# Message loops of a graph network: half of the one-hots on ScalarE, block numbers loaded in twos

### What is the reference?

```python
def _mlp(x, w1, b1, w2, b2):
    return jax.nn.relu(x @ w1 + b1) @ w2 + b2
...
for w1, b1, w2, b2 in [(m0w1, m0b1, m0w2, m0b2), (m1w1, m1b1, m1w2, m1b2)]:
    h_src, h_dst = (node_emb[src], node_emb[dst])
    m_fwd = _mlp(jnp.concatenate([h_src, edge_emb, h_dst], axis=-1), w1, b1, w2, b2)
    m_bwd = _mlp(jnp.concatenate([h_dst, edge_emb, h_src], axis=-1), w1, b1, w2, b2)
    new_emb = node_emb + jax.ops.segment_sum(m_fwd, dst, num_segments=num_nodes) + jax.ops.segment_sum(m_bwd, src, num_segments=num_nodes)
    node_emb = _mlp(new_emb, aw1, ab1, aw2, ab2)
```

### What does the change do?

In the message loops VectorE makes only the first one-hot of a pair. ScalarE makes the second: the square of (target minus column) into a scratch tile, then relu(1 - square), two pairs ahead. TensorE waits for both. The sixteen block numbers of an iteration are no longer loaded into registers at its start; VectorE loads two at the head of each pair's `add`, TensorE two behind each pair's `local_part`, for the next pair. ScalarE's wait at the head of a pair asks for one more pair of `sums` than before.

```diff
+        dst_sq = take(2 * P).rearrange("p (n f) -> p n f", n=2)
...
+                def square(i, n):
+                    act.activation(dst_sq[:, n % 2, :], iota128[:, :], ACT.Square, scale=-1.0,
+                                   bias=dloc[:, bass.ds(i * BODY + (2 * n + 1), 1)]).then_inc(L.squares, 1)
+
+                def hot(n, count):
+                    act.wait_ge(L.squares, count + 1)
+                    act.activation(onehot[:, n % 4, 1, :], dst_sq[:, n % 2, :], ACT.Relu, scale=-1.0,
+                                   bias=ones[:, 0:1]).then_inc(L.onehot_act, 1)
+
+                square(0, 0)
+                square(0, 1)
+                hot(0, 0)
+                hot(1, 1)
                 turned_out(0, 0)
                 with act.Fori(0, ITERS) as i:
                     for n in range(PAIRS):
-
-                        act.wait_ge(L.mm, START + i * PAIRS + (n - 2))
+                        act.wait_ge(L.mm, START + i * PAIRS + (n - 1))
                         turned_out(n + 1, i * PAIRS + (n + 1))
                         if n:
                             relu(i, n - 1)
+                        square(i, n + 2)
+                        hot(n + 2, i * PAIRS + (n + 2))
                     relu(i, PAIRS - 1)
...
                 def hot(i, n):
-                    for k in range(2):
-                        last = dve.tensor_scalar(onehot[:, n % 4, k, :], iota128[:, :],
-                                                 dloc[:, bass.ds(i * BODY + (2 * n + k), 1)], None, ALU.is_equal)
-                    last.then_inc(L.onehot, 1)
+                    dve.tensor_scalar(onehot[:, n % 4, 0, :], iota128[:, :],
+                                      dloc[:, bass.ds(i * BODY + 2 * n, 1)], None, ALU.is_equal).then_inc(L.onehot, 1)
...
-                def add(i, n, blks):
+                def add(i, n):
+                    blks = nc.values_load_multi_w_load_instructions(
+                        blkrow[0:1, bass.ds(i * BODY + 2 * n, 2)], engines=DVE_ENGINE, min_val=0, max_val=NB - 1,
+                        skip_runtime_bounds_check_because="a chunk's block is a count of at most NB - 1 blocks")[1]
                     dve.wait_ge(L.mm, START + i * PAIRS + (n + 1))
...
+            def pair_blocks(i, n):
+                return nc.values_load_multi_w_load_instructions(
+                    blkrow[0:1, bass.ds(i * BODY + 2 * n, 2)], engines=PE_ENGINE, min_val=0, max_val=NB - 1,
+                    skip_runtime_bounds_check_because="a chunk's block is a count of at most NB - 1 blocks")[1]
...
                     pe.wait_ge(L.onehot, count + 1)
+                    pe.wait_ge(L.onehot_act, count + 1)
...
                 with pe.Fori(0, ITERS) as i:
-                    blks = block_numbers(i)
+                    blks = pair_blocks(i, 0)
                     for n in range(PAIRS):
                         turned(n + 1, i * PAIRS + (n + 1))
                         local_part(i, n, blks)
+                        if n < PAIRS - 1:
+                            blks = pair_blocks(i, n + 1)
                         if n:
-                            sums(i, n - 1, blks)
-                    sums(i, PAIRS - 1, blks)
+                            sums(i, n - 1)
+                    sums(i, PAIRS - 1)
```

More of the change, by code:

```diff
@@ L71 @@
 ACCW = D + TYPES
-ARENA = 39100
+ARENA = 39360
 GROUPS = -(-NB // 4)
@@ L449, in __init__ @@
                 self.onehot = sem(f"m{m}_onehot")
+                self.onehot_act, self.squares = sem(f"m{m}_onehot_act"), sem(f"m{m}_squares")
                 self.turned = sem(f"m{m}_turned")
@@ L1398, in total @@
                                       ALU.add).then_inc(L.summed, 1)
-                def add(i, n, blks):
+                def add(i, n):
+                    blks = nc.values_load_multi_w_load_instructions(
+                        blkrow[0:1, bass.ds(i * BODY + 2 * n, 2)], engines=DVE_ENGINE, min_val=0, max_val=NB - 1,
+                        skip_runtime_bounds_check_because="a chunk's block is a count of at most NB - 1 blocks")[1]
                     dve.wait_ge(L.mm, START + i * PAIRS + (n + 1))
                     for k in range(2):
-                        add_chunk(L.added, i * BODY + (2 * n + k), blks[2 * n + k], D,
+                        add_chunk(L.added, i * BODY + (2 * n + k), blks[k], D,
                                   sum_ps[n % 2][:, k * D:(k + 1) * D])
@@ L1422, in message @@
                         if n:
-                            add(i, n - 1, blks)
+                            add(i, n - 1)
                         if n == 4:
                             list_half(gring, srcidx, 0, i * BODY + BODY, L.idx_ready)
-                    add(i, PAIRS - 1, blks)
+                    add(i, PAIRS - 1)
                     list_half(gring, srcidx, 1, i * BODY + (BODY + HALF), L.idx_ready)
@@ L1882, in local_part, with sums @@
                                              ot_bf[:, n % 4, k * P:(k + 1) * P],
-                                             piece[:, bass.ds(blks[2 * n + k], 1), :].rearrange("p a f -> p (a f)"),
+                                             piece[:, bass.ds(blks[k], 1), :].rearrange("p a f -> p (a f)"),
                                              start=at == 0, stop=at == 2)
                     last.then_inc(L.pre, 1)
-                def sums(i, n, blks):
+                def sums(i, n):
                     pe.wait_ge(L.relu, START + i * PAIRS + (n + 1))
```

### What does the profiler show before the change?

The page is one execution under the profiler, slowest core; times in us unless marked ns, Lnnn a source line. Parts: engine busy times, 40 slices in busy tenths (PEclk is TensorE's granted clock), DMA queues, the critical chain, the costliest instruction groups (busy, mean ns, idle before and its releaser), DMA issues.

```text
span 4880.4 us, 87232 instructions
## 1 busy us (share of the span) xinstructions
PE 3554.8 (73%) x19274; PEld 2837.3 (58%) x19275; DVE 2621.6 (54%) x8615; ACT 1167.5 (24%) x2765; POOL 3029.4 (62%) x3120
## 2 busy tenths in 40 slices
PE   6986665888889999677777686777668844442877
PEld 4765554777768888545554664555456533331775
DVE  6333335665515555577777447777744144445355
ACT  2321110000011111333333663333356300001411
POOL 0157777777717777277777546777657777773720
PEclk9999895555555555688888898888889655555997
DMA  9234333222311111467777656777765211113983
GB/s 296 64 105 133 130 124 80 52 53 53 50 28 50 52 53 52 53 171 187 189 186 169 169 132 179 188 190 189 174 164 140 83 53 52 52 53 36 400 277 98
DMA packets 599153, 605.04 MB, mean 124 GB/s; under 512 B 119729, under 2 KB 492954, under 8 KB 598953
## 3 DMA queue, kind: packets, MB, share of 16 engines
q0 software_dynamic: 138432, 353.24, 27.3%
q1 hardware_dynamic: 460650, 250.91, 19.4%
HBM read 401.59 MB, written 202.32 MB: 124 GB/s over the span
## 4 chain that ended last, share of the span: by engine, by line
PE 32%; issue 17%; POOL 17%; DVE 14%; DMA 12%; DVEq 5%; ACT 2%; POOLq 0%; ACTq 0%; SPq 0%
PE psum L1861 10%; POOL records L755 7%; POOL arena L761 5%; DMA arena<-table_y,gather_index_ring 4%; DVE arena L1300 3%; PE psum L1853 3%; DMA arena<-src_local_by_group 3%; POOL arena L822 2%; DVEq L1303 2%; PE psum L1857 2%; DVE arena L1396 2%; DVE arena L1383 2%; DMA arena<-backward_messages,run_of_lane 2%; PE psum L2022 2%; PE psum L1835 2%
## 5 line engine op out<-in xcount | busy, mean ns | idle before, releaser
L761 POOL DMA_INDIRECT arena<-table_uw,gather_index_ring x864 | 875.4, 1013 | 489.3 <-issue 237.5
L1861 PE MATMUL psum<-arena 128*128 128x128 f32 x2592 | 925.6, 478 | 292.9 <-DMA arena<-table_y,gather_index_ring 274.7
L1300 DVE TENSOR_TENSOR arena<-arena,psum 128x128 f32 (+1 forms) x2412 | 691.6, 287 | 779.2 <-PE psum L1861 487.0
L1861 PEld LDWEIGHTS psum<-arena 128*128 128x128 f32 x2592 | 671.0, 329 | 351.2 <-DVE arena L1300 271.2
L761 POOL DMA_INDIRECT arena<-table_h,gather_index_ring x432 | 408.4, 945 | 240.6 <-issue 112.5
L761 POOL DMA_INDIRECT arena<-x_in_rows,gather_index_ring x432 | 425.4, 985 | 139.2 <-issue 115.1
L755 POOL DMA_INDIRECT records<-arena,sort_index_ring x392 | 381.8, 974 | 199.6 <-issue 118.5
L761 POOL DMA_INDIRECT arena<-table_y,gather_index_ring x432 | 409.5, 948 | 131.7 <-issue 100.3
L1891 PE MATMUL psum<-arena 128*128 128x128 f32 x1728 | 332.1, 319 | 176.4 <-ACT arena L1009 159.0
L1881 PE MATMUL psum<-arena 128*128 x2592 | 455.1, 317 | 0.0
L1891 PEld LDWEIGHTS psum<-arena 128*128 128x128 f32 x1728 | 247.1, 206 | 270.7 <-DVE arena L1300 234.6
(11 more groups left out here) (290 smaller groups left out, 5937.9 us busy)
## 6 DMA issues: line engine op xcount, KB each, us to landing
backward_messages<-arena SPq DMA_DIRECT2D x108, 516.0 KB
arena<-records SPq DMA_DIRECT2D x108, 512.0 KB
arena<-src_local_by_group SPq DMA_DIRECT2D x126, 256.0 KB, 8.4
source_rows<-arena SPq DMA_DIRECT2D x1, 27648.0 KB
arena<-source_rows SPq DMA_DIRECT2D x54, 512.0 KB, 4.6
arena<-table_uw,gather_index_ring POOLq DMA_INDIRECT x864
arena<-ea_in_rows SPq DMA_DIRECT2D x98, 128.0 KB, 2.2
table_y<-arena SPq DMA_DIRECT2D x25, 384.0 KB, 3.1
```

The source lines that it names most:

```text
L761: pool.indirect_dma_start(out=gat_sb[:, n, k, 0:wide], out_offset=None, in_=rows, in_offset=bass.IndirectOffsetOnAxis(ap=gring[:, 2 * n + ...
L1300: dve.tensor_tensor(slot, slot, ps, ALU.add).then_inc(p_added, 1)
L1861: last = pe.matmul(sum_ps[n % 2][:, k * 256:k * 256 + D], onehot[:, n % 4, k, :], gat_sb[:, n, k, 0:D], start=True, stop=True)
```

### How fast was the old version?

| | |
|---|---|
| median of 3 runs | 4915.79 us (4912.67 to 4920.4) |
| the profiled execution | 4882.18 us, span 4880.4 us |
| first and last transpose of the message loops (L1873) | 2079.2 and 3570.2 us |
| 2200 to 2600 us, busy: PE, DVE, ACT, POOL | 295.54, 313.06, 131.59, 289.87 us |
| the same stretch: granted TensorE clock, DMA share | 0.86, 0.72 |

### What did the forecast say?

VectorE's chain was taken to bound the message loops, with GpSimd the limit afterwards at 2.65 us a pair: 0.15 us times 432 pairs, 65 us off, gives 4851 us, 8 times in 10 between 4822 and 4905.

### Did it help?

The kernel now needs 0.61% less time.

The changed kernel takes 4885.65 us, the median of 15 runs (4862.97 to 4892.76), against 4914.52 us for the kernel before in 15 runs: 0.9939 of it, with a 95% interval of 0.9921 to 0.9957.

A forecast was written before the change was run, and what follows sets the result against it.

The forecast's parts named there:

- VectorE's chain sets the pace: Message loops: VectorE and its chain set 2.80 us a pair; after the change GpSimd limits at 2.65 us with jitter.
- VectorE's need of 2.40 to 2.55 us: Message loops: VectorE's time a pair after saving about 0.24 us by the one-hot and up to 0.19 by the load.
- GpSimd's floor of 2.60 us a pair: Message loops: GpSimd's own need for gathers and their issue, 1.30 us a gather, 0.20 us a pair below VectorE's pace.
- The turn's load goes and its spread copies are hidden: Iteration's turn: the 1.49 us load of sixteen numbers becomes 0.19 us loads behind the half total, saving up to 0.19 us a pair.
- The argument from eighty matmuls of the last pass: TensorE, last pass: eighty matmuls ran without a gap despite a load of eight numbers ahead of every eight, so loads can hide.
- The one-hot is worth about 0.24 us of VectorE a pair: Message loops: of the 0.49 us for a pair's two one-hots, moving one off VectorE saves about 0.24 us.
- ScalarE's square and relu, 0.26 us each: ScalarE, message loops: two added instructions of 128 columns, with waits 0.7 us, taking it from 1.0 to 1.7 us a pair.
- the slower case: ScalarE's square and one-hot come late for the transposes: 3.0 us a pair, about 5000 us; chance of slower 0.15.
- this ring: Message loops: transposes, copy, relu, square, second one-hot, next transposes; estimated at 2.4 to 2.5 us, fitting with little slack.

The follow-up runs named there:

- second profile of before: The kernel before, unchanged, profiled once more: 4898.23 us in its profiled execution, iterations of 22.72 and 22.60 us.

### Why the direction was right and the size was not

**The main cause of the measured 29 us.** The change takes 1.5 to 1.7 us out of every iteration's turn and 0.1 to 0.2 us out of most pairs of VectorE's work, but VectorE then waits for gathers that have not landed, 25.2 us in 400 where it was 3.9. The turn is what carries the gain: with only the block numbers loaded in twos the kernel took 4880.62 us (0.9951 of before), with only the one-hot moved 4895.69 (0.9984). The gathers are late mainly because GpSimd gets its list of rows for the next iteration only at VectorE's pair 4. With the two halves of that list handed over behind pairs 2 and 6, and nothing else altered, the changed kernel took 4815.19 us (0.9821 of before), the waits for gathers fell to 0.9 us in 400, and the change was worth 73 us against the kernel before with the same early lists (4888.12 us).

**The step that failed: VectorE's chain sets the pace, so a quicker VectorE makes GpSimd the limit, 2.65 us a pair.** It took GpSimd's waiting behind VectorE's total (28.3 us in 400) for lost time that ends by itself when VectorE's work shrinks. The profile named the total, but the gather buffer that GpSimd needed next had been free for about 11 us by then. What GpSimd waited for, once an iteration, was the copy of the gather list that stands behind the total in VectorE's program. With the lists earlier, the idle time before an iteration's first gather went from 1.55 us to 0.30 (means, its usual pause of 0.30 included). So there was a loop: the list handed over at pair 4, six gathers one after the other, the landing of pair 2's (5.75 us behind issue on average), pair 2's half total, and on to pair 4 and the next list. In the trace of the changed kernel its parts (means over all iterations but the first and the last two of each loop) are 13.16 us from an iteration's first gather to pair 2's half total, 8.09 to the next list and 0.98 to the next first gather, 22.23 us in all; in the second profile of before they are 13.53, 8.20 and 0.98. The six gathers take 7.6 us and the landing most of the rest of the 13.16, so quicker work of VectorE could not shorten this part further. Measured: 2.78 us a pair, and not 2.65.

**VectorE's need of 2.40 to 2.55 us, and GpSimd's floor of 2.60 us a pair: the floor is borne out once the lists come early, the need only in so far as it is no more than that.** The changed kernel then ran at 2.60 us a pair, with GpSimd never idle beyond its usual pause, so VectorE needs at most as much; its need by itself was not measured. The kernel before with the same early lists stayed at 22.3 to 22.4 us an iteration, or 2.79 us a pair (4888.12 us).

**The turn's load goes and its spread copies are hidden: right in effect, mis-sized in price.** A load of two numbers takes VectorE's queue 0.53 us, not 0.19. It is hidden under the 0.69 us half total while VectorE is busy, and shows 0.24 us where VectorE comes out of a wait. With only this part of the change the kernel took 4880.62 us (0.9951), as quick as with all of it within the intervals. The argument from eighty matmuls of the last pass that ran without a gap is weaker than it was put: the profile counts two instructions for each matmul there (864 for 432 chunks), so a load of eight numbers stands ahead of every sixteen of the eighty, not of every eight.

**The one-hot is worth about 0.24 us of VectorE a pair: a little high, and worth little alone.** Two one-hots advance VectorE's timeline by about 0.39 us, so one is worth 0.2. With only the one-hot moved the kernel took 4895.69 us (0.9984, interval 0.9966 to 1.0001).

**ScalarE's square and relu, 0.26 us each: too low.** They took 391 and 402 ns. The four instructions of a pair now sum to 1.80 us (391 + 402 + 384 + 625 ns), not 1.7 with waits, and the slower case, in which this ring holds the transposes, did not come: TensorE waited for the second one-hot 0.5 us in 400. The Trainium skill's page "ScalarE: Activation LUTs", section "What ACT_TABLE_LOAD costs", gives an instruction with a per-partition bias about 280 ns plus 0.833 ns a column; the estimate by it is 387 ns for 128 columns, and the trace agrees.

**What stays open.** How much of the landing time of 5.75 us the edge traffic makes. With one eighth of the edge loads it was 4.79 us; leaving out the stores as well was not tried. In the last iteration of each loop, which takes 34.3 and 33.3 us from pair 0 to pair 7 in the changed kernel, VectorE waits 11.4 and 11.3 us for the landing of an earlier store of backward messages. The wait is gone with one eighth of the edge loads, but why a store lands so late only there is not shown.

### What carries over to other kernels?

When two engines seem to wait for each other, draw the loop: what hands the next round its addresses, how long the transfers take to land, and who needs the first of them. A saving off that loop turns into waiting on it, and moving the hand-over earlier can cost nothing and free more than the saving itself. Where the profile names a releaser that had long been done, look in the program for what stands right behind it, and compare stage by stage before you believe a difference of spans.

### What did the runs show of the hardware?

- An ACTIVATE of 128 columns with a per-partition bias took 391 to 402 ns, as long as the copy of 256 columns without one (384 ns). The one-hot that stayed on VectorE took 301 ns in one instruction, and the two that replace its like on ScalarE 793 ns together.
- VectorE's queue took 0.53 us to load two numbers into registers (median of 432) and mostly about 1.5 us for sixteen, so by these two sizes about 0.4 us of a load is independent of the count (an estimate). Under a running instruction of 0.69 us the load of two cost nothing, behind a wait 0.24 us.
- The same unchanged stage took 75.0 us at a granted clock of 0.52 and 57.6 us at 0.80, from one kernel's profile to the next, which was as much as the difference of the two spans. GpSimd's pause over this stage is 72.5 to 74.7 us in six of the eight profiles taken here and 54.4 and 56.6 us in the other two.
